# A Mamba block with router and LoRA: output and up products with the tokens stationary and the weights moving

### What does this kernel compute?

```python
# in_proj, causal convolution, SiLU, selective scan, group norm and gate give yn [tokens, 4096]
out = yn @ out_proj_w.T
h = layernorm(x + out)                     # over the 4096 features, eps 1e-5
top1 = argmax(h @ gate_w.T, -1)            # 4 experts
delta = one_hot(top1) applied to (h @ lora_A.T) @ lora_B.T     # rank 8 for each expert
y = layernorm(h + h @ W_up.T + delta)      # over the 4096 features
```

### Which lines change?

The second half becomes token-major. A product has 128 tokens x 128 features of the activations stationary and 512 weight columns moving: block b of 8, token chunk c of 16, again 32 matmuls each and 128 products for each matrix. Weights come in blocks of 4 MB, each in four quarters of 1 MB that go around a ring of seven buffers (four more for block 1, one for the very last quarter). The first eight products go through their quarters four at a time. A token is now a partition, so `bn_stats` and `bn_aggr` on VectorE give mean and variance, and the normalisation is one ScalarE (at the end also VectorE) operation with scale and bias per partition. h is written as bf16 and transposed to feature-major by SBUF-to-SBUF DMA transposes on the sync queue; the f32 h for the residual is not stored, but computed again from r (`rows_h`). Reloaded tiles use three buffers instead of four, evictions six PSUM banks instead of four, residual tiles four instead of three. Chunks 11 to 15 of z stay in SBUF and are normalised as soon as each is complete; the last product order goes through them chunk by chunk. The output is written as [tokens, features], and x is read in that layout too.

```diff
-    HT = NT // 2
-    group = []
-    for mat, tts in ((0, range(HT)), (0, range(HT, NT)), (1, range(HT))) + tuple(
-            (1, (tt,)) for tt in range(HT, NT)):
-        pairs = [(oc, tt) for oc in (range(31, -1, -1) if (mat, tts) == (1, (HT,)) else range(32)) for tt in tts]
-        if not group:
-            pairs = [(oc, tt) for tt in tts for oc in range(6)] + pairs[6 * HT:]
-        group += [(mat, oc, tt) for oc, tt in pairs]
+    group = [(0, b, c) for c4 in (0, 4) for b in range(2) for c in range(c4, c4 + 4)]
+    group += [(0, b, c) for b in range(2, 8) for c in range(8)]
+    group += [(0, b, c) for b in range(8) for c in range(8, 16)]
+    group += [(1, b, c) for b in range(8) for c in range(8)]
+    group += [(1, b, c) for b in range(6) for c in range(8, 16)]
+    group += [(1, b, c) for b in (6, 7) for c in range(8, 11)]
+    group += [(1, b, c) for c in range(11, 16) for b in (6, 7)]
     NG = len(group)
+    NB = 32
+    M1 = NG // 2
...
+    def wbuf(k):
+        if 4 <= k < 8:
+            return wearly[k - 4], d_we[k - 4], 16
+        if k == 4 * NB - 1:
+            return wlast, d_wl, 16
+        r = k if k < 4 else k - 4
+        return wring[r % 7], d_wr[r % 7], 16 * (r // 7 + 1)
+    def w_prior(k):
+        return None if k < 11 or k == 4 * NB - 1 else k - 7 if k >= 15 else k - 11
...
+    w_at = {G: [] for G in range(-1, NG)}
+    for k in range(8, 4 * NB):
+        n, p = k // 4, w_prior(k)
+        if p is None:
+            w_at[2 + (k - 8) if k < 11 else last_use[NB - 7]].append(k)
+        elif first_use[n] <= last_use[p // 4] + 2:
+            w_at[last_use[p // 4] - (p % 4 < 2)].append(k)
+        else:
+            w_at[min(last_use[p // 4] + 2 * max(p % 4 - 1, 0), first_use[n] - 2)].append(k)
...
+    jobs_at = {G: [] for G in range(NG)}
+    now_at = {G: [] for G in range(NG)}
+    loaded = []
+    G, room = 0, 0.0
+    for mat in range(2):
+        for c in range(16):
+            if stays(mat, c):
+                bs = range(8)
+                now_at[end_of[mat, c]] += [(mat, c, b) for b in bs]
+                continue
+            for b in range(8):
+                if G < end_of[mat, c] + 2:
+                    G, room = end_of[mat, c] + 2, 0.0
+                jobs_at[G].append(len(loaded))
+                loaded.append((mat, c, b))
+                room += 0.8 if (mat, c // 8) != (1, 1) else 0.4
+                if room >= 1.0:
+                    room -= 1.0
+                    G += 1
...
         def load_ln(j):
-            k, tt, ic = job(j)
-            if j >= 4:
-                e.wait_ge(d_lo[j % 4], 16 * (j // 4))
-                if k == 0 or j < 32 * NT + 4:
-                    e.wait_ge(a_h, min(j - 3, 32 * NT))
-            else:
+            mat, c, b = loaded[j]
+            i = j % 3
+            if j == 0:
                 e.wait_ge(v_gt, 32 * NT)
-            G = gidx[k, ic, tt]
-            e.wait_ge(d_rs[G % 3], 16 * (G // 3 + 1))
-            e.dma_start(lr[j % 4], rows((r_sp, z_sp)[k], L, ic * 128, 128, tt * TT, TT)).then_inc(d_lr[j % 4], 16)
-        gidx = {g: G for G, g in enumerate((m, o_, t) for m, o_, t in group)}
-        for G in range(3, 7):
-            load_res(e, G)
+            elif 3 <= j < NJ0 + 3:
+                e.wait_ge(a_ap, j - 2)
+            elif j >= NJ0 + 3:
+                e.wait_ge(d_lo[i], 16 * lo_count(j - 3))
+            g = G_of[mat, b, c]
+            e.wait_ge(d_rs[g % 4], 16 * spills(g % 4, g))
+            e.dma_start(lr[i], rows((r_sp, z_sp)[mat], DM, c * 128, 128, b * 512, 512)).then_inc(d_lr[i], 16)
...
+            if G > 0:
+                for j in jobs_at[G - 1]:
+                    mat, c, b = loaded[j]
+                    if mat == 0:
+                        e.wait_ge(a_ap, j + 1)
+                        e.dma_start_transpose(hsl(c, b), hb[j % 2]).then_inc(d_ht[j % 2], 16)
+            for mat, c, b in now_at[G]:
+                if on_vector(b):
+                    store_now(e, c, b)
...
+        def product(G, q):
+            mat, b, c = group[G]
+            n = block_of(mat, b, c)
+            ps = PS[G % 6]
+            if q == 0:
+                if G >= 6:
+                    e.wait_ge(v_r, G - 5)
+                if mat == 1:
+                    if G < M1 + 8 or M1 + 64 <= G < M1 + 72:
+                        for i in range(2):
+                            e.wait_ge(d_ht[i], 64 * (c + 1))
+                        e.wait_ge(VH.sem, VH.at(c // 4, "zm"))
+                        e.wait_ge(g_lz, 3)
+                    s = n - 16
+                    if first_use[n] == G:
+                        e.wait_ge(d_bst[s % 2], 16 * (s // 2 + 1))
+                    e.matmul(ps[0:128, 0:512], zm[:, c * 128:(c + 1) * 128], bst[s % 2], start=True, stop=False)
+            if first_use[n] == G:
+                _, sm, value = wbuf(4 * n + q)
+                e.wait_ge(sm, value)
+            w = wbuf(4 * n + q)[0]
+            for k in range(8):
+                dc = 8 * q + k
+                if mat == 0 and b == 0 and c % 4 == 0:
+                    e.wait_ge(v_gt, c // 4 * 32 + dc + 1)
+                mm = e.matmul(ps[0:128, 0:512], ych(c, dc), w[:, k * 512:(k + 1) * 512],
                               start=(dc == 0 and mat == 0), stop=(dc == 31))
-            mm.then_inc(p_g, 1)
-            for mat_s, tt_s in stat_at:
-                if stat_at[mat_s, tt_s] == G:
-                    n = mat_s * NT + tt_s
-                    e.wait_ge(v_acc, end_of[mat_s, tt_s] + 1)
-                    e.wait_ge(g_acc, end_of[mat_s, tt_s] + 1)
-                    if n > 0:
-                        e.wait_ge(VS.sem, VS.at(n - 1, "var"))
-                    else:
-                        e.wait_ge(VS_free, 1)
-                    e.matmul(PSE[0:128, 0:TT], ones128, acc1[tt_s % 2], start=True, stop=True)
-                    e.matmul(PSF[0:128, 0:TT], ones128, acc2[tt_s % 2], start=True, stop=True).then_inc(p_st, 1)
+            if q == 3:
+                mm.then_inc(p_g, 1)
+            elif last_use[n] == G:
+                mm.then_inc(p_wf, 1)
+        for G in range(NG):
+            if G in (0, 4):
+                for q in range(4):
+                    for g in range(G, G + 4):
+                        product(g, q)
+            elif G >= 8:
+                for q in range(4):
+                    product(G, q)
...
+        def rows_h(G):
+            mat, b, c = group[G]
+            e.wait_ge(d_xs[G % 4], 16 * (G // 4 + 1))
+            e.wait_ge(v_nb, c + 1)
+            e.activation(xr[G % 4], xr[G % 4], AF.Identity, scale=rstd[c], bias=nmr[c]).then_inc(a_hx, 1)
         e.wait_ge(p_mm, NM)
-        load_res(e, 0)
-        load_w(e, 2)
-        load_res(e, 1)
-        load_w(e, 3)
-        load_res(e, 2)
-        for G, (mat, oc, tt) in enumerate(group):
+        e.wait_ge(VY.sem, VY.all(NU))
+        e.wait_ge(GY.sem, GY.all(NU))
+        e.wait_ge(PY.sem, PY.all(NU))
+        for k in range(2, 8):
+            load_w(e, k)
+        for G, (mat, b, c) in enumerate(group):
             for n in gates_at[G]:
                 silu_gate(n)
-            r = zsl(tt, oc) if stays(mat, tt) else rr[G % 3]
-            e.wait_ge(v_r, G + 1)
-            if G >= 2:
-                e.wait_ge(g_acc, G - 1)
-            e.activation(sq[G % 2], r, AF.Square).then_inc(a_sq, 1)
-            if not stays(mat, tt):
-                e.dma_start(rows((r_sp, z_sp)[mat], L, oc * 128, 128, tt * TT, TT), r).then_inc(d_rs[G % 3], 16)
-            for n in w2_at.get(G + 1, ()):
-                load_w(e, n)
-            if G < 2:
-                load_w(e, 4 + G)
-            for mat_s, tt_s in stat_at:
-                if stat_at[mat_s, tt_s] == G:
-                    deviation(mat_s, tt_s)
+            n = mat * 16 + c
+            if not stays(mat, c):
+                e.wait_ge(v_r, G + 1)
+                e.dma_start(rows((r_sp, z_sp)[mat], DM, c * 128, 128, b * 512, 512), xr[G % 4]).then_inc(
+                    d_rs[G % 4], 16)
+            if end_of[mat, c] == G:
+                e.wait_ge(v_ag, n + 1)
+                e.activation(rstd[n], mv2[n][:, 1:2], AF.Ln, bias=epsc).then_inc(AS.sem, 1)
+                e.wait_ge(AS.sem, AS.at(n, "ln"))
+                e.activation(rstd[n], rstd[n], AF.Exp, scale=-0.5).then_inc(AS.sem, 1)
+                for _, _, k in now_at[G]:
+                    if not on_vector(k):
+                        e.wait_ge(AS.sem, AS.at(n, "rstd"))
+                        e.wait_ge(v_nb, n + 1)
+                        e.activation(zsl(c, k), zsl(c, k), AF.Identity, scale=rstd[n], bias=nmr[n]).then_inc(a_o, 1)
+                        store_now(e, c, k)
+            if M1 <= G + 1 < NG:
+                rows_h(G + 1)
             for j in jobs_at[G]:
-                k, t, ic = job(j)
-                e.wait_ge(g_h, j + 1)
-                if k == 0:
-                    e.dma_start(rows(h1f_sp, L, ic * 128, 128, t * TT, TT), lr[j % 4]).then_inc(d_lo[j % 4], 16)
```

(159 more changed lines are left out.)

246 lines of the change are left out of this document (84 added, 162 removed).

### Where does the old version spend its time?

How to read it: one execution, slowest core, us unless ns; L and a number is a source line. 1 busy time by engine, 2 the same in 40 slices (tenths; PEclk the granted TensorE clock), 3 DMA queues, 4 the chain that set the end, 5 groups by cost and what they waited for, 6 DMA issues and landing times.

```text
span 4345.0 us, 69585 instructions; the slowest of 8 cores (4320.7 to 4345.0 us)
## 1 busy us (share of the span) xinstructions
PE 4225.4 (97%) x21344; PEld 1948.4 (45%) x21344; DVE 2095.3 (48%) x3480; ACT 1408.3 (32%) x2461; POOL 1637.5 (38%) x1665
## 2 busy tenths in 40 slices
PE   6999999999999999999999799999999999999996
PEld 3544444444444444444444344444444444444442
DVE  0256666666656666666663443323332333233344
ACT  0044555555555555454553111112111111110000
POOL 1034444444444444344433211124441444234455
PEclk9999999999999999999999999999999999999998
DMA  9766656666666666666636778759895888579885
GB/s 162 161 112 125 126 116 127 125 118 128 124 120 126 120 123 126 119 128 118 124 84 132 196 187 206 202 164 245 236 245 167 226 239 233 183 229 262 243 270 198
DMA packets 488630, 725.03 MB, mean 167 GB/s; under 512 B 201576, under 2 KB 320488, under 8 KB 466728
## 3 DMA queue, kind: packets, MB, share of 16 engines
q1 hardware_dynamic: 365224, 262.14, 26.0%
q0 software_dynamic: 33040, 177.64, 25.5%
q10 hardware_dynamic: 90000, 280.80, 19.5%
HBM read 667.85 MB, written 251.13 MB: 212 GB/s over the span
## 4 chain that ended last, share of the span: by engine, by line
PE 90%; DMA 7%; DVE 1%; POOL 1%; issue 1%; SPq 0%; ACT 0%; ACTq 0%; DVEq 0%; POOLq 0%
PE PS L730 50%; PE PS L816 35%; DMA out_fm<-AR 2%; DMA AR<-z_sp 2%; PE PS L775 1%; DMA AR<-wo_bf 1%; DMA AR<-xt 1%; PE PS L789 1%; PE PS L796 1%; PE PS L783 1%; DMA AR<-wu_bf 1%; PE PS L811 1%; DVE AR L1221 0%; POOL AR L1376 0%; PE PS L839 0%
## 5 line engine op out<-in xcount | busy, mean ns | idle before, releaser
L730 PE MATMUL PS<-AR 128*128 128x512 bf16 x10240 | 2258.3, 380 | 22.6 <-DMA AR<-xt 20.9
L816 PE MATMUL PS<-AR 128*128 128x512 bf16 x8192 | 1798.7, 380 | 26.9 <-DMA AR<-wo_bf 26.8
L730 PEld LDWEIGHTS PS<-AR 128*128 128x128 bf16 x10240 | 1002.5, 98 | 1218.0 <-issue 30.2
L816 PEld LDWEIGHTS PS<-AR 128*128 128x128 bf16 x8192 | 802.5, 98 | 1000.6 <-issue 44.0
L1371 POOL TENSOR_TENSOR AR<-AR 128x512 f32<-128x512 f32 x248 | 354.8, 1431 | 1025.8 <-ACT AR L967 1023.0
L1084 DVE SCALAR_TENSOR_TENSOR AR<-AR 128x256 f32<-128x256 bf16 x1152 | 560.1, 495 | 164.6 <-ACT AR L861 80.8
L1172 DVE TENSOR_TENSOR AR<-PS,AR 128x512 f32<-128x512 f32 x256 | 176.8, 691 | 926.6 <-PE PS L816 926.3
L967 ACT ACTIVATE AR<-AR 128x512 f32<-128x512 f32 x256 | 161.2, 630 | 1116.6 <-DVE AR L1172 932.3
L1341 POOL TENSOR_TENSOR AR<-AR 128x512 f32<-128x512 f32 x128 | 161.5, 1262 | 954.9 <-DVE AR L1127 954.9
L1022 DVE CAST AR<-PS 128x512 bf16<-128x512 f32 x320 | 219.5, 686 | 397.6 <-PE PS L730 397.2
L1376 POOL TENSOR_TENSOR AR<-AR 128x512 f32<-128x512 f32 x224 | 301.1, 1351 | 108.8 <-DVE AR L1194 106.0
(11 more groups left out here) (110 smaller groups left out, 2213.8 us busy)
## 6 DMA issues: line engine op xcount, KB each, us to landing
AR<-win_t POOLq DMA_DIRECT2D x160, 512.0 KB, 7.8
AR<-wu_bf ACTq DMA_DIRECT2D x72, 1024.0 KB, 9.3
AR<-wo_bf ACTq DMA_DIRECT2D x64, 1024.0 KB, 8.3
wo_bf<-wout_t POOLq DMA_DIRECT2D x64, 512.0 KB, 7.4
wu_bf<-wup_t POOLq DMA_DIRECT2D x64, 512.0 KB, 7.6
r_sp<-AR ACTq DMA_DIRECT2D x128, 256.0 KB, 5.9
AR<-r_sp SPq DMA_DIRECT2D x128, 256.0 KB, 7.8
h1f_sp<-AR ACTq DMA_DIRECT2D x128, 256.0 KB, 6.8
```

The lines of the kernel that those rows point to most:

```text
L730: mm = e.matmul(ps[0:128, 0:TT], wcols(i, dc), xsl(it, dc), start=(dc == 0), stop=(dc == 31))
L816: mm = e.matmul(ps[0:128, 0:TT], w2(tile_of[G], dc), ysl(tt, dc), start=(dc == 0 and mat == 0), stop=(dc == 31))
```

### What were the times without the change?

| | us |
|---|---|
| median of 3 runs | 4361.95 (4350.35 to 4368.15) |
| the profiled execution | 4346.53 |
| its span, slowest core | 4345.0 |
| spans of the 8 cores | 4320.7 to 4345.0 |
| TensorE matmul busy | 4225.4 |
| VectorE busy | 2095.3 |
| ScalarE busy | 1408.3 |
| GpSimd busy | 1637.5 |
| the 8192 main matmuls of the second half | 1798.7 |

### Faster or slower?

Change in run time: -1.2%.

The changed kernel takes 4308.43 us (median) against 4361.07 us of the kernel before in the same comparison: ratio 0.9875, 95% interval 0.9844 to 0.9906, which is 1.25% faster. The profiled execution has a span of 4306.8 us on its slowest core (4345.0 us before). Some executions, of either kernel, run several per cent longer on some cores, at a lower clock; medians are over all executions, ratios over the undisturbed ones alone.

A forecast was written before the change was run, and what follows sets the result against it. It took TensorE to bound the kernel where the change acts: 14 (statistics) + 25 (weight waits) - 10 (new waits) + 15 (tail) = 44 us less, predicting 4316 us, 8 times in 10 between 4275 and 4355.

The forecast's parts named there:

- The floor: TensorE in the second half: the 8192 matmuls of 512 columns stay, 6.91 us for 32, so this time should not move.
- The statistics products, 14 us: Mid-stage on TensorE: seven f32 pairs ahead of the last product, about 1.9 us each with waits, go; 14 us less.
- Up-projection weights: TensorE's 13.7 us of waits for them, part of about 40 us of weight waits, of which about 25 come back.
- About 10 us of new waits at block changes: Each block's fourth quarter can be requested only about 10 us ahead of its use; a 1024 KB load took 9.9 us.
- The way to a slower kernel that it named: Fourth quarter 5 us late at about 30 block changes: 150 us of waits, about 4455 us; slower by over 0.5%: 0.11.
- The entry: Start of second half: 26.8 us of out-projection weight waits, longest 14.2, part of 40 us of which about 25 return.
- The tail, 28 us: After the last product: 43 us falls to 28, 15 less; three buffers for reloaded z tiles make ScalarE run late.
- The h transposes, nothing: They replace the h stores and copies on queues that have room, and were given no gain or cost.

### Why was the prediction right in its sum and wrong in two of its steps?

The prediction said 4316 us (4275 to 4355), 44 us less than before; measured were 4308.4 us, 52.6 us less by the medians and 37 us less on the mean of the cores in the two profiled executions. The main cause of the gain is that TensorE, which bounds the second half, stands or works for something else less often ahead of the last product (26 us on the mean of the cores). About 11 us of it are the f32 statistics products, which TensorE no longer does: put back alone in the changed kernel they moved its last product by 11.0 us. About 16 us are waits for up-projection weights and the slower clock after the longest of them, which other transfers had made: with the z reloads and output stores of the kernel before cut to an eighth, its second half became 17.5 us shorter, of which 1.9 us lie in other waits. The shorter tail adds 11 us. The entry into the second half gave back nothing, some 2 us less than nothing; that leaves under 2 us unassigned. The time gained more than this, because it is the slowest core's and the cores of the changed kernel end closer together; why they do was not separated.

**The floor.** It said that the main matmuls keep their rate. They do: 6.91 us for 32, before and after.

**The statistics products, 14 us.** Right in kind and somewhat high: put back alone as seven f32 pairs they moved the last product by 11.0 us and the mean span by 8.6 us.

**Up-projection weights.** It counted their waits (13.7 us on the slowest core, 12.3 us on the mean) as mostly won, and they are (0.9 us). In the kernel before, with only its z reloads and output stores cut to an eighth, those waits fell to 0.2 us, with the weight loads unchanged: there traffic made them. The change cuts the traffic of that stage from 263 to 213 GB/s, by the size of the loads all of it weight reads (44 loads of 1 MB in 355 us against 25 in 330 us, 130 against 79 GB/s), because a weight block serves eight products instead of one. That this is the reason in the changed kernel too is argued, not shown: it also meets new weights less often and requests them in another order, and no run put the traffic back. In the kernel before a long wait is worth more than its length: 14.7 us of waits on one core cost 20.5 us of matmuls.

**About 10 us of new waits at block changes: this step failed.** It took 9.9 us for the landing of the fourth quarter of a block, the median of the old, crowded stage. Loads of 1 MB land in 6.5 to 8.4 us in the new one (medians of the cores), and the waits are 0.9 us. The way to a slower kernel that it named, in which each of 30 block changes loses 5 us, fell with it.

**The entry: this step failed too.** It expected most of the 26.8 us of out-projection waits back, by six weight requests at once, four products to a quarter and six banks. The weights did come in time, and the six banks then ran out: 25.3 us of wait for the first eviction, which stood behind 16 gate multiplications, whose gates stood behind the yn transposes. These landed after up to 22 to 25 us on each core, beside eight weight loads of 1 MB requested within 18.6 us; in the kernel before 7 to 12 us were the most. With the multiplications moved behind the evictions the last product came 8.6 us earlier. With half of the weights requested only after the transposes, the first gate load went out 12.3 us earlier, of the 20 us by which the change had made it later, and nothing was won (24.9 us of waits in other names). The weight loads come from ScalarE's queue and the transposes from the sync queue, and they slowed each other all the same. The Trainium skill says in "DMA: Bandwidth & Descriptors", section "Issuing engines are not separate DMA queues", that transfers started by different engines end up on the same 16 DMA engines and interleave. With that statement the trace agrees, with 25.1 us on the slowest core of the changed kernel against 8.0 us on that of the kernel before.

**The tail, 28 us.** The mechanism was right: reloaded z tiles in three buffers are asked for faster than load, scaling and store allow, and the last evictions wait for ScalarE. The size was low: 32.3 us on the mean and 35.0 us on the slowest core. Without those 24 reloads and their stores the tail was 11.3 us, so they cost 21 us; it had expected 14 us (28 with them, 14 without). The gain was 11 us, not 15.

**The h transposes, nothing.** That held: TensorE's waits behind the entry are 0.9 us, all for weights. The queues were not idle, though; their share is 0.75 between 2900 and 3350 us, after 0.81 in the kernel before.

The two failed steps nearly cancelled, and that is luck: 15 us were expected from weights and new waits together (25 less 10), and about 14 came (16 less 2), by another road. Statistics products and tail each gave 3 to 4 us less than forecast, and the closer ends of the cores, which it did not name, more than made up for it in the time. Two of its figures are 2 to 3 us beside their own working: the sum gives 4318 us from the median of before, and the slower outcome that it named 4458 us, not 4455.

### What carries over to other kernels?

Price a wait by the load on the queues at that place, and the landing time of a transfer by the load after the change, not before it: cutting the other traffic of one stage took away waits that looked like late requests. Where several engines run fixed programs, look at what stands ahead of the cheap instruction that frees a buffer; 16 multiplications and 24 reloads each held up a 0.7 us eviction. At this entry, with a DMA share of 0.94 to 1.00, moving the weight requests only moved the wait. What was not tried is to leave transfers out there, or to give TensorE products that need none of them.

### What did the runs show of the hardware that was not expected?

- A long wait can cost more than itself. After the 29.1 us wait at the start of the changed kernel, stationary loads follow each other 0.43 us apart (2485.34, 2485.76, 2486.19 us) and not 0.216: the granted clock is 0.50 from 2484.9 to 2488.0 us, the lower of TensorE's two clock levels, 1.2 against 2.4 GHz. In the kernel before it fell after waits of 4.7 and 2.9 us (0.66 and 0.83 over the 10 us around their ends) and stayed at 1.00 after six waits of 0.6 to 1.8 us. The Trainium skill puts it so in "TensorE: Matmul & The Clock Gate", Part 1: "the default state is throttled, and activity releases the throttle", and the trace agrees.
- A DMA transpose issued beside many other transfers can hold its issuing queue: one issue from the sync queue took 18.4 us (at 2426.6 us in the changed kernel), against 5.5 us at most on the slowest core of the kernel before, and the residual loads behind it were issued only at 2459.2 us.
- ScalarE's pass over 128x512 f32 with scale and bias per partition took 0.81 us, against 0.63 us for the plain square of before.
